# A decoder layer on one core: ScalarE casts three early chunks of gate and up weights, VectorE's and GpSimd's small work is reordered

**Profiler page.** The page is one execution under the profiler, slowest core; times in us unless marked ns, Lnnn a source line. Parts: engine busy times, 40 slices in busy tenths (PEclk is TensorE's granted clock), DMA queues, the critical chain, the costliest instruction groups (busy, mean ns, idle before and its releaser), DMA issues.

```text
span 1537.3 us, 25710 instructions
## 1 busy us (share of the span) xinstructions
PE 1502.0 (98%) x9310; PEld 1242.6 (81%) x9310; DVE 856.0 (56%) x1800; ACT 576.0 (37%) x1105; POOL 495.0 (32%) x331
## 2 busy tenths in 40 slices
PE   6999999999999999999999999999999889999998
PEld 5888888888888888888888778888888667887886
DVE  4633343334443334533344677777766998676766
ACT  4331212211211212211121266666666666444453
POOL 2441203004004003021040265444442646464533
PEclk9999999999999999999999999999999999999999
DMA  5110100101001001001000100000000000000001
GB/s 171 56 55 1 56 1 1 56 0 52 4 2 56 0 1 55 1 2 62 1 1 0 42 10 10 9 9 5 9 6 9 16 11 1 1 3 26 28 1 55
DMA packets 35328, 34.00 MB, mean 22 GB/s; under 512 B 12164, under 2 KB 27539, under 8 KB 35223
## 3 DMA queue, kind: packets, MB, share of 16 engines
q1 hardware_dynamic: 35222, 32.60, 6.6%
HBM read 27.87 MB, written 4.19 MB: 21 GB/s over the span
## 4 chain that ended last, share of the span: by engine, by line
PE 93%; DVE 4%; issue 2%; ACT 1%; DMA 0%; POOL 0%; SPq 0%; DVEq 0%; ACTq 0%
PE c_ps_g L2260 10%; PE a_kv_ps L50 8%; PE a_kv_ps L52 8%; PE a_kv_ps L51 8%; PE c_ps_y L2276 7%; PE b_ps_x L822 6%; PE a_q_ps L50 4%; PE a_q_ps L52 4%; PE a_q_ps L51 4%; PE a_last_ps L50 4%; PE a_last_ps L52 4%; PE a_last_ps L51 4%; PE a_kvm_ps L408 4%; PE a_num_ps L417 4%; PE b_ps_s L879 3%; PE b_ps_l L895 2%
## 5 line engine op out<-in xcount | busy, mean ns | idle before, releaser
L540 DVE COPY a_kv_diag<-a_kvm_ps 64x130 f32<-64x130 f32 x256 | 74.4, 290 | 451.7 <-PE a_kvm_ps L408 449.9
L2357 DVE SCALAR_TENSOR_TENSOR c_acc<-c_ps_g,c_gu_s,c_acc 128x512 f32<-128x512 f32 x264 | 192.1, 749 | 67.5 <-ACT c_acc L2327 34.9
L314 ACT ACTIVATE a_k_rows<-a_kv_ps 128x256 f32<-128x256 f32 x128 | 49.1, 384 | 398.4 <-PE a_kv_ps L52 398.4
L277 POOL TENSOR_TENSOR a_odd<-raw,ones 128x1024 fp32r<-128x1024 f32 (+1 forms) x12 | 29.2, 2464 | 270.3 <-PE a_last_ps L52 270.3
L563 DVE TENSOR_TENSOR x<-x,a_last_ps 128x512 f32<-128x512 f32 x128 | 88.0, 688 | 32.0 <-PE a_last_ps L52 31.6
L329 ACT ACTIVATE a_q_cols<-a_q_ps 128x512 f32<-128x512 f32 x64 | 38.1, 598 | 177.4 <-PE a_q_ps L52 177.4
L50 PE MATMUL a_kv_ps<-even,a_h_colsh 128*128 128x512 f32 x256 | 103.0, 402 | 0.0
L52 PE MATMUL a_kv_ps<-even,a_h_colsl 128*128 128x512 f32 x256 | 101.2, 395 | 0.0
L51 PE MATMUL a_kv_ps<-even,a_h_colsh 128*128 128x512 f32 x256 | 100.8, 394 | 0.0
L50 PE MATMUL a_kv_ps<-a_odd,a_h_colsh 128*128 128x512 f32 x256 | 100.2, 391 | 0.0
L52 PE MATMUL a_kv_ps<-a_odd,a_h_colsl 128*128 128x512 f32 x256 | 99.8, 390 | 0.0
(11 more groups left out here) (403 smaller groups left out, 3962.9 us busy)
## 6 DMA issues: line engine op xcount, KB each, us to landing
raw<-in_L_attn_Wk SPq DMA_DIRECT2D x8, 512.0 KB, 4.9
raw<-in_L_attn_Wv SPq DMA_DIRECT2D x8, 512.0 KB, 6.2
raw<-in_L_attn_Wq SPq DMA_DIRECT2D x8, 512.0 KB, 3.7
raw<-in_L_attn_Wo SPq DMA_DIRECT2D x8, 512.0 KB, 6.7
x<-in_x SPq DMA_DIRECT2D x3, 1024.0 KB, 11.2
out_x<-x SPq DMA_DIRECT2D x3, 1024.0 KB, 4.2
normed<-in_ctx SPq DMA_DIRECT2D x16, 128.0 KB, 2.1
raw<-in_L_xattn_Wq SPq DMA_DIRECT2D x1, 1024.0 KB, 5.3
```

Source lines behind the costliest of these rows:

```text
L540: ins = dve.tensor_copy(kv_diag[p][at, :, AUG * e:AUG * (e + 1)], kvm_ps[at, 0:PAIRS * 2 * AUG].rearrange("p (j e) -> p j e", j=PAIRS) [:, ...
L2357: dve.scalar_tensor_tensor(acc, self.psum("group", n, q), self.gu_s[:, a, n % self.C, k:k + 1], acc, ALU.mult, ALU.add).then_inc(self.summ ...
```

**Starting point.**

- median of 3 runs: 1539.08 us (1538.08 to 1540.44)
- the profiled execution's own time: 1539.11 us
- its span: 1537.3 us
- TensorE, matmul: 1502.0 us busy, 98%
- VectorE: 856.0 us, 56%
- ScalarE: 576.0 us, 37%
- GpSimd: 495.0 us, 32%
- chain that ended last: TensorE 93%, VectorE 4%, issue 2%, ScalarE 1%

**Task.**

```python
x = x + linear_attention(layernorm(x), Wq, Wk, Wv, Wo, bo)      # 32 heads of 64, relu(q), relu(k)
x = x + cross_attention(layernorm(x), ctx, pos, Wq, Wkv, Wout, bout)   # 32 heads of 16, axial rope, softmax
x = x + ffn(layernorm(x), gate_up_packed, gate_up_scales, down_packed, down_scales)

w_gu = dequant_fp4(gate_up_packed) * scales      # 2816 x 512, 4 bits a weight, one scale per 128 inputs
w_down = dequant_fp4(down_packed) * scales       # 512 x 1408
gate, up = split(x @ w_gu.T)
y = (silu(gate) * up) @ w_down.T
y = y / sqrt(mean(y * y) + 1e-6)
```

**Change tried.**

`cast_early` keeps chunk 0; ScalarE casts chunks 1 to 3 with `cast_gate_up` at three places of its tail. Batches 0 to 2 are normalised by VectorE (`normalise` with VectorE as its engine) in place of ScalarE. Beside this, instructions change places in the queues: on TensorE the transposes of the first gate and up chunk, those of `turn_out(b, 1)` and `turn_attn(b)`, and the wait for the last output sum; on ScalarE `attn_high` and `down_high`; on VectorE the cuts and joins, the statistics of the last three batches (now in steps 7 to 9) and the variances of parts 1 to 3; on GpSimd the inverse roots that follow from these. In `vector_step` the cuts of a chunk stand in two blocks, behind sums 4 and 7, where they stood singly behind sums 3, 4, 6 and 7.

```diff
@@ -1684,9 +1684,10 @@
         self.turn_last_k(pe, 3)
         self.project_out(pe, z, range(3, 6))
         ffn.turn_x(pe, 1)
-        self.project_out(pe, z, range(6, 12))
-
+        self.project_out(pe, z, range(6, 9))
         ffn.turn_gate_up(pe, 0)
+        self.project_out(pe, z, range(9, 12))
+
         self.logits(pe, b, 1, 3)
         self.logits_t(pe, a, 0, 2)
         self.weigh_values(pe, a, 0, 1)
@@ -1725,12 +1726,13 @@
         ffn.group(pe, 0, 7)
         self.weigh_values(pe, b, 1, 3)
         ffn.start_step(pe, 1)
-        for q in range(3):
+        for q in range(2):
             ffn.group(pe, 1, q)
         self.turn_out(pe, b, 1)
-        ffn.group(pe, 1, 3)
+        for q in range(2, 4):
+            ffn.group(pe, 1, q)
+        self.turn_attn(pe, b, False)
         ffn.turn_gate_up(pe, 3)
-        self.turn_attn(pe, b, False)
         for q in range(4, 6):
             ffn.group(pe, 1, q)
         self.project_out(pe, b, range(12))
@@ -1746,20 +1748,17 @@
         self.copy_q_cols(act, b, 1, 0)
         self.copy_k_cols(act, b, 1, 0)
         ffn.copy_scales(act)
-        ffn.normalise_early(act, 0)
         self.exponential(act, z, 3)
         self.copy_max(act, a)
         ffn.x_high(act, 0)
         self.copy_q_cols(act, b, 1, 1)
         self.copy_k_cols(act, b, 1, 1)
-        ffn.normalise_early(act, 1)
         self.copy_out(act, z, 1)
         self.copy_q_cols(act, b, 1, 2)
         self.copy_k_cols(act, b, 1, 2)
-        ffn.normalise_early(act, 2)
         self.exponential(act, a, 0)
+        self.attn_high(act, z)
         self.copy_v(act, b, 1)
-        self.attn_high(act, z)
         self.copy_q_cols(act, b, 1, 3)
         self.exponential(act, a, 1)
         self.copy_k_cols(act, b, 1, 3)
@@ -1767,24 +1766,27 @@
         ffn.normalise_early(act, 3)
 
         ffn.place_gate_up(act, 0)
+        ffn.cast_gate_up(act, 1)
         self.exponential(act, a, 2)
         self.copy_out(act, a, 0)
         ffn.x_high(act, 2)
         self.exponential(act, a, 3)
-        ffn.down_high(act, 0)
         self.copy_max(act, b)
         ffn.x_high(act, 3)
         self.copy_out(act, a, 1)
+        ffn.down_high(act, 0)
         ffn.place_gate_up(act, 1)
         for i in range(2):
             ffn.first_group(act, 0, i)
         self.exponential(act, b, 0)
+        self.attn_high(act, a)
         ffn.down_high(act, 1)
-        self.attn_high(act, a)
         self.exponential(act, b, 1)
+        ffn.cast_gate_up(act, 2)
         self.exponential(act, b, 2)
         self.copy_out(act, b, 0)
         ffn.place_gate_up(act, 2)
+        ffn.cast_gate_up(act, 3)
         self.exponential(act, b, 3)
         ffn.load_silu(act)
         ffn.down_high(act, 2)
@@ -1807,55 +1809,60 @@
         self.measure_output(dve, z - 1)
         ffn.start_vector(dve)
         self.scale_heads(dve, z, 0)
+        ffn.normalise(dve, 0)
         ffn.ln.factors(dve, 0)
         self.maxima(dve, b, 0)
+        for j in range(4):
+            ffn.cut_bits(dve, 0, j)
         ffn.x_low(dve, 0)
+        ffn.join_code(dve, 0)
         self.maxima(dve, b, 1)
-        ffn.ln.variances(dve, 1)
+        ffn.normalise(dve, 1)
         self.scale_heads(dve, z, 1)
-        ffn.code(dve, 0)
+        ffn.normalise(dve, 2)
         self.attn_low(dve, z)
         self.maxima(dve, b, 2)
         ffn.code(dve, 1)
         ffn.x_low(dve, 1)
 
-        self.add_output(dve, z)
         self.maxima(dve, b, 3)
         self.split_max(dve, b)
+        self.add_output(dve, z)
+        self.scale_heads(dve, a, 0)
         ffn.x_low(dve, 2)
-        self.scale_heads(dve, a, 0)
-        ffn.code(dve, 2)
+        for j in range(4):
+            ffn.cut_bits(dve, 2, j)
+        ffn.x_low(dve, 3)
         ffn.down_low(dve, 0)
-        ffn.x_low(dve, 3)
-        self.measure_output(dve, z)
         self.scale_heads(dve, a, 1)
-        ffn.code(dve, 3)
-        ffn.ln.variances(dve, 2)
+        ffn.join_code(dve, 2)
         self.attn_low(dve, a)
         ffn.add_group(dve, 0, 2)
         ffn.down_low(dve, 1)
         ffn.add_group(dve, 0, 3)
-        ffn.code(dve, 4)
+        ffn.ln.variances(dve, 1)
+        ffn.code(dve, 3)
         ffn.add_group(dve, 0, 4)
+        self.scale_heads(dve, b, 0)
         self.add_output(dve, a)
-        self.scale_heads(dve, b, 0)
         ffn.add_group(dve, 0, 5)
+        for j in range(4):
+            ffn.cut_bits(dve, 4, j)
         ffn.add_group(dve, 0, 6)
         ffn.down_low(dve, 2)
         ffn.add_group(dve, 0, 7)
-        self.measure_output(dve, a)
         self.scale_heads(dve, b, 1)
         for q in range(2, 4):
             ffn.add_group(dve, 1, q)
         self.attn_low(dve, b)
         for q in range(4, 6):
             ffn.add_group(dve, 1, q)
-        ffn.code(dve, 5)
+        ffn.join_code(dve, 4)
         self.add_output(dve, b)
         ffn.add_group(dve, 1, 6)
         ffn.down_low(dve, 3)
         ffn.add_group(dve, 1, 7)
-        self.measure_output(dve, b)
+        ffn.code(dve, 5)
 
     BATCHES, MEASURED = (0, 12, 16), 36
 
@@ -2309,6 +2316,8 @@
         m = 0
         for q in range(self.GROUPS):
             self.group(pe, n, q)
+            if n == 2 and q == 0:
+                pe.wait_ge(self.attention.added, done(self.NB - 1))
             if n >= 2:
                 self.downs(pe, n - 2, range(m, m + share[q]))
                 m += share[q]
@@ -2426,24 +2435,21 @@
         decodes = self.decodes(n + 2)
         if n >= 1 and self.batch_turned(n - 1) is not None and not self.decodes(n + 1):
             self.x_low(dve, self.batch_turned(n - 1))
-        self.add_group(dve, n, 2)
-        self.add_group(dve, n, 3)
+        for q in range(2, 5):
+            self.add_group(dve, n, q)
         if decodes:
-            self.cut_bits(dve, c + self.AHEAD + 2, 0)
-        self.add_group(dve, n, 4)
-        if decodes:
-            self.cut_bits(dve, c + self.AHEAD + 2, 1)
+            for j in range(2):
+                self.cut_bits(dve, c + self.AHEAD + 2, j)
         self.add_group(dve, n, 5)
         if self.decodes(n):
             self.down_low(dve, c + self.AHEAD)
         self.add_group(dve, n, 6)
-        if decodes:
-            self.cut_bits(dve, c + self.AHEAD + 2, 2)
         self.add_group(dve, n, 7)
         if decodes and self.batch_turned(n) is not None:
             self.x_low(dve, self.batch_turned(n))
         if decodes:
-            self.cut_bits(dve, c + self.AHEAD + 2, 3)
+            for j in range(2, 4):
+                self.cut_bits(dve, c + self.AHEAD + 2, j)
             self.join_code(dve, c + self.AHEAD + 2)
         if tb >= 1 and c == 6:
             self.mean_squares(dve, self.PARTS[tb - 1])
@@ -2484,17 +2490,16 @@
             pool.affine_select(out=self.ident16[:, :], in_=self.ident16[:, :], compare_op=ALU.not_equal, fill=1.0, base=0,
                                pattern=[[-1, P]], channel_multiplier=1).then_inc(self.ident16_made, 1)
             self.ln.pool(pool, 0)
+            self.cast_early(pool, 0)
             for c in range(4):
-                self.cast_early(pool, c)
                 self.scale_down(pool, c)
-            for q in range(1, 3):
-                self.ln.pool(pool, q)
+            self.ln.pool(pool, 1)
             self.pool_step(pool, 1)
             self.scale_down(pool, 4)
-            self.pool_step(pool, 2)
-            self.ln.pool(pool, 3)
-            for n in range(3, STEPS):
+            for n in range(2, STEPS):
                 self.pool_step(pool, n)
+                if n in range(11, 13):
+                    self.ln.pool(pool, n - 9)
             for i in range(self.PASSES - 1, len(self.PARTS)):
                 self.invert_rms(pool, i)
 
@@ -2510,7 +2515,6 @@
 
         @block.tensor
         def _(pe):
-            pe.wait_ge(self.attention.added, done(NB - 1))
             for n in range(2, STEPS):
                 self.tensor_step(pe, n)
             self.downs(pe, STEPS - 2, range(12))
@@ -2518,11 +2522,14 @@
 
         @block.vector
         def _(dve):
-            self.vector_step(dve, 2)
-            dve.wait_ge(self.attention.measured, NB)
-            self.ln.variances(dve, 3)
-            for n in range(3, STEPS):
+            for n in range(2, STEPS):
                 self.vector_step(dve, n)
+                if n in range(7, 10):
+                    self.attention.measure_output(dve, NB + n - 10)
+                elif n in range(10, 12):
+                    if n == 10:
+                        dve.wait_ge(self.attention.measured, NB)
+                    self.ln.variances(dve, n - 8)
             self.multiply(dve, STEPS - 1)
             dve.wait_ge(self.h_lo, STEPS - 1)
             self.h_low(dve, STEPS - 1)
```

**After the run.** Faster: a run takes 0.77% less time than it did.

The changed kernel takes 1526.85 us (median of 4 runs, 1526.59 to 1530.33); the kernel before, run beside it, 1539.76. The ratio is 0.9923, 95% interval 0.9906 to 0.9940, so 9 to 14.5 us are gained. Forecast were 1529.6 us, with a range from 1525.2 to 1534.8. Direction and range hold; the gain was taken 2.75 us too small, and the time lies 0.35 us from the one that the fifth rival named (about 1526.5).

The account below looks back on a forecast made before the run. TensorE idled 11.2 us, mostly waiting for VectorE, whose bit cuts GpSimd disturbed. Gains of 1.2, 2.5 and 5.8 us in three stretches sum to 9.5: 1539.1 to 1529.6 us, range 1525.2 to 1534.8.

Parts of the forecast that it names:

- fifth rival: Whole changed part: gains nearer the best case, bounds taken at their better ends, about 1526.5 us; chance 0.04.
- Up to T: Cross attention's tail until `turn_out(a, 0)` starts (1201.38 us before): 1.2 us gained, bounds 0.05 and 1.8.
- the price of a normalising beside GpSimd's remaining cast: Cross attention's tail, VectorE: 0.54 us alone, up to 1.6 beside GpSimd; about one of the later two caught.
- Rival (1): Cross attention's tail: GpSimd blocks normalisings for whole instructions, 0.65 us less gained, 1530.3 us; chance 0.12.
- T to G: From the start of `turn_out(a, 0)` to group 0 of step 2: 2.5 us gained, bounds 1.3 and 4.1.
- chunk 4's cuts and `scale_down(3)`: Between sums 5 and 6 of step 0: one blocks the other, costing group 1 of step 1 some 1.1 us.
- Come free as they end: Last batch: exponentials 2 and 3 unhindered by casts of chunks 2 and 3; without cover each costs 2.09 us.
- Rival (4): ScalarE's queue: casts paid in full, two exposed (4.2 us) plus another 2.9 us pause, 1543.7 us; chance 0.06.
- G to N: From group 0 of step 2 to group 0 of step 9, 61.5 us before: 5.8 gained, bounds 2.9 and 8.0.
- The floor: Steps 2 to 8 without waits: 4 x 7.45 + 3 x 7.9 = 53.5 us; 2.2 us above it forecast.
- Rival (2): Steps 2 to 6: cut pairs still meet GpSimd, only the long pause goes, 2.9 gained, 1532.5 us; chance 0.21.
- Rival (3): Step 2: `code(5)` meets GpSimd, sums come 3 us late, the pause merely moves, 1536.6 us; chance 0.14.

Follow-up runs that it names:

- e6: Changed kernel with the first three normalisings back on ScalarE at their old places; 1530.65 us.
- e10: Changed kernel with `attn_low(a)` again behind chunk 3's code on VectorE and `attn_high(a)` behind `down_high(1)` on ScalarE; 1529.41 us.
- e4: Changed kernel with the last batches' statistics, the variances of parts 2 and 3 and GpSimd's powers back at their old places; 1528.25 us.
- e2: Changed kernel with the casts of chunks 1 to 3 on GpSimd again; 1526.48 us.
- e8: Changed kernel with chunk 3 cast twice on ScalarE, the second cast waiting for the first; 1526.07 us.
- v1: Changed kernel with chunk 1 cast on GpSimd again and cast 4 ahead of `down_high(3)` on ScalarE; 1524.34 us.
- e7: Kernel before with the new order of the cuts in each step and nothing else; 1535.55 us.
- e5: Changed kernel with both the old cut order and the old places of statistics and variances; 1533.56 us.
- v2: Changed kernel with `place_gate_up(0)` behind `x_high(2)` and cast 4 ahead of `down_high(3)` on ScalarE; 1525.49 us.
- e1: Changed kernel with each step's cuts again one by one behind sums 3, 4, 6 and 7; 1531.55 us.

**Why the prediction was right, and where its sizes were off.**

**Up to T (1.84 us, forecast 1.2).** The step from `logits(b, 3)` to T was right: 3.76 us where 3.8 were worked out, with a wait of 1.06 where about 1.3 were said. Mis-sized was `project_out(z)`: 0.7 was taken for its earlier start, it is 1.3, the upper bound, and it has no wait at all. By e6 the normalisings' move is worth 0.6 of it; the other 0.7 was not taken apart. The step that failed is the price of a normalising beside GpSimd's remaining cast. VectorE's timeline in the changed kernel:

```profile
1187.79 1.36 DVE L2227 TENSOR_SCALAR normed<-x,c_ln_mean_var,c_ln_rstd 128x512 f32<-128x512 f32 x1
...
1189.68 1.20 DVE L2227 TENSOR_SCALAR normed<-x,c_ln_mean_var,c_ln_rstd 128x512 f32<-128x512 f32 x1
1191.18 0.69 DVE L1277 TENSOR_TENSOR b_attn_colsl<-b_ps_x,b_attn_colsh 128x512 fp32r<-128x512 f32 x1 [0.29 <-ACT b_attn_colsh L1113]
```

GpSimd's beside it:

```profile
1186.83 3.78 POOL L2145 TENSOR_SCALAR raw<-raw 128x1024 bf16<-128x1024 f16 x1 [4.88 <-DVE raw L2129]
1190.58 1.50 POOL L2154 TENSOR_TENSOR c_down_rows<-raw,c_down_s 128x512 f32<-128x512 f16 x1
```

Both later ones were caught (1.36 and 1.20 us in place of the 0.54 that the first took, which met no GpSimd work). They still cost nothing: when they were through, VectorE waited 0.29 us for ScalarE's high half. I had priced the collision, but not the slack behind it. Rival (1), and with it the rule of the Trainium skill that I had weighed, page "SBUF — State Buffer", section "Who interferes with whom", said that the second normalising would stand until the cast ends. It ended at 1189.15, the cast at 1190.61: that rule does not hold for this cast. The 1.58 us that spoke for the rival, and the 1.6 that I took as the price, are not a cast's: in the kernel before, the ten normalisings that took 1.58 to 1.60 us each started together with a tensor-tensor of GpSimd (the first at 939.61, 1.58 us long, with one at 939.62 of 1.28 us).

**T to G (3.87, forecast 2.5).** `group(0, 0)` comes 4.58 us after T, worked out were 4.55. `project_out(a)` comes 5.30 after that. The wait for the transfers of the maxima, 0.31 where 0.2 was taken, lies in these 5.30, so 0.8 stands against 1.0 (1.2 less 0.2); e10 shows that the order of `attn_low(a)` and `attn_high(a)` gives it, 1.22. From `project_out(a)` to G 1.78 us were gained, where +0.2 was taken with bounds up to 1.6. (By the prediction's own terms, 0.5 and 0.83 less 1.1 for each collision, the upper bound is 1.33, and the lower bound of T to G 1.1, not 1.3; neither decides here.) Failed is the step by which chunk 4's cuts and `scale_down(3)` would collide and hold group 1 of step 1 for 1.1 us. The cuts took their undisturbed 1.43 us, since `scale_down(3)` came only at their end, and it was GpSimd that was slowed. VectorE's timeline, then GpSimd's:

```profile
1217.54 1.43 DVE L2123 TENSOR_SCALAR raw<-c_packed 128x192 uint32<-128x192 uint32 x8
```

```profile
1218.52 1.67 POOL L2154 TENSOR_TENSOR c_down_rows<-raw,c_down_s 128x512 f32<-128x512 f16 x1 [8.48 <-PE c_ps_g L2175]
```

Group 1 of step 1 has no wait. The added wait for the last output sum, behind group 0 of step 2, shows no idle time: it cost nothing, as said. Undone one at a time, the statistics cost 0.65 us of this stretch (e4), the order around `attn_low(a)` 1.22 (e10) and the casts of chunks 2 and 3 1.47 (e2). Of these 1.47, 1.40 lie behind `project_out(a)`, where the sum had no gain from the casts. `group(0, 0)` comes 4.57 after T in e2 too, so its 1.28 is not the casts'; which move gives it was not taken apart.

**The casts.** "Come free as they end" held, by 0.03 us for the last. For chunk 1 the cast is not free: `turn_out(a, 0)` waits 1.06 us behind it, as the sum had it. Rival (4) did not come about. e8 shows what it would have cost: 2.08 us more on ScalarE ahead of that exponential were 2.05 of TensorE's. I let it decide where chunk 3's code ends later than `place_gate_up(2)`, with 0.6 us to spare; in the trace it is 0.94 (1213.86 and 1214.80). It was the other end, the exponential, that had no slack.

**G to N (6.64, forecast 5.8).** 54.86 us where 55.7 were worked out. The floor was right (steps 3 to 5, without x, take 7.53, 7.52 and 7.55 where 7.45 were estimated; steps 7 and 8, with x, 7.92 and 7.90). The 2.2 us above it were 1.4. Mis-sized was the blocking, 0.1 to 0.2 a step and 1.3 in all: steps 3 to 5 show 0.07 to 0.10 each, and apart from step 2 all steps together some 0.5. Step 2 took 8.28 us, 0.83 above the floor, where 0.9 was taken for `code(5)`. The size is right, but partly by luck: what TensorE waits for there is cast 4 (0.64), which was not foreseen. With that wait gone, in v1, `code(5)` shows: step 2 takes 8.27, the same 0.64 now lost to a low half that stands behind it. What I had not seen is which edit does it. I summed over the new cut order, the moved variances and `code(5)` as if each carried a share. e7 shows the cut order alone giving 6.72, and e5 that undoing two edits costs 7.24 where they cost 2.92 and 0.58 one by one. Rival (2), that the blocking moves along with the pairs, fell: some pairs are still held (0.89 to 1.80 us for the two cuts behind sum 7, where an undisturbed pair takes 0.75), but nothing behind them is due. Rival (3), a pause ahead of step 2's sums, did not come: there is no wait for VectorE from G to N.

**Past N** TensorE's time to the end differs by under 0.02 us: the moved statistics are covered, as said.

In sum the forecast left 2.85 us on the table over three stretches, mostly for collisions that happen where the next instruction is not yet due. Rival (5) took the bounds at their better ends; its 0.04 was too little, as two of the upper bounds (1.3 for `project_out(z)`, 1.6 for the last part of T to G) were reached or passed.

**What to carry to other kernels.**

An instruction that is held by another engine costs only what stands behind it: put those that can be held behind what the critical engine waits for, not ahead of it (two of a step's four cuts, each moved behind the next sum, gave 6.7 of the 12 us). Two edits that remove the same pause must be tested together and apart, since undoing either alone makes both look small. And when a wait is taken away, look for the next one behind it: in v1 and v2 the wait for cast 4 gave way to one of the same 0.64 us. Before a cast or a copy is moved to an engine "with pauses", find for each place the instruction behind it that another engine waits for, and its slack: here one place cost 1.06 us, one had 0.03 to spare.

**What the runs showed of the hardware.**

GpSimd held VectorE in two ways. Its cast, a tensor-scalar of 3.78 us, let a normalising through after 1.36 us and single cuts after 0.25; its tensor-tensor instructions of 1.3 us held an instruction of a cut for as long as they ran (1.34 us, the longest one of e1), and two of them in a row held the two instructions of one cut for 2.58 us in all. The ten normalisings of the kernel before that started with a tensor-tensor of 1.28 to 1.31 us took 1.58 to 1.60, where 0.54 is the shortest. The holding seems to go both ways: in the changed kernel `scale_down(3)` took 1.67 us beside the end of the cuts and `scale_down(0)` 1.50 beside the end of a normalising, where chunks 1 and 2 took 1.32 and 1.35.

The granted clock near 900 us differs between executions whose instructions there are the same. Busy time from 910 to 920 us, in the profiled runs of the changed kernel, of e1, and of v1, in this order:

```profile
910.00:920.00 10.00, 9.70 (x100) 6.83 (x99) 9.16 (x18) 5.40 (x8) 4.99 (x4) 0.88 0.01 2
```

```profile
910.00:920.00 10.00, 9.49 (x108) 6.80 (x105) 9.79 (x21) 6.36 (x10) 3.94 (x4) 1.00 0.01 4
```

```profile
910.00:920.00 10.00, 10.00 (x78) 7.33 (x79) 6.97 (x16) 4.44 (x6) 3.78 (x3) 0.50 0.01 2
```

The clock is 0.88, 1.00 and 0.50 (the lower level, 1.2 GHz, for all 10 us). In the 10 us ahead TensorE was busy for 8.3 to 8.5 us in each of the three, with a mean clock of 0.95, 1.00 and 0.81, so the two falls began there. From the start of the trace to `logits(a, 3)` the three runs took 1177.26, 1174.39 and 1179.16 us, 4.8 us apart: more than the edits of most experiments above move. What decides on it is open.
